# Expert blocks of 384 list slots instead of 512, and seven block inputs in the ring instead of five

**Profile.** One profiled execution on the slowest core, in us unless ns is written; L12 is line 12 of the kernel. 1 busy time (PEld: TensorE's weight loads), 2 busy tenths in 40 slices (PEclk: granted clock), 3 DMA queues, 4 the chain that ended last, 5 costly groups with the idle time before them and its releaser, 6 DMA issues.

```text
span 1089.9 us, 20994 instructions
## 1 busy us (share of the span) xinstructions
PE 892.0 (82%) x6059; PEld 714.4 (66%) x6059; DVE 797.5 (73%) x3228; ACT 678.1 (62%) x1923; POOL 597.1 (55%) x669
## 2 busy tenths in 40 slices
PE   3231259999979999999999999999999615999991
PEld 3121147777757888888778887787877514777771
DVE  6888738888847666667776677767777766888883
ACT  7221147777756877777777777677776304777771
POOL 1256625666665444454456754576756751666554
PEclk9655569999989999999999999999999856999996
DMA  9914726777645000000004000000000002777764
GB/s 325 353 43 143 286 77 228 239 243 261 206 142 192 2 2 2 2 2 2 1 2 170 17 12 2 2 16 17 11 2 17 26 30 75 239 238 245 265 220 145
DMA packets 58593, 122.67 MB, mean 113 GB/s; under 512 B 8296, under 2 KB 33264, under 8 KB 51568
## 3 DMA queue, kind: packets, MB, share of 16 engines
q1 hardware_dynamic: 47760, 100.38, 27.0%
q0 software_dynamic: 9984, 20.73, 5.6%
q10 hardware_dynamic: 736, 0.22, 0.1%
HBM read 77.67 MB, written 43.63 MB: 111 GB/s over the span
## 4 chain that ended last, share of the span: by engine, by line
PE 69%; DVE 14%; POOL 7%; issue 6%; ACT 2%; DMA 1%; POOLq 0%; DVEq 0%; SPq 0%; ACTq 0%
PE pair L791 9%; PE pair L809 9%; PE pair L843 7%; PE pair L820 7%; PE pair L731 4%; PE pair L732 4%; PE pair L733 4%; PE pair L700 3%; PE pair L702 3%; PE pair L701 3%; PE pair L711 3%; PE pair L712 3%; PE pair L719 3%; POOL pair_out L526 2%; POOL lists L518 2%
## 5 line engine op out<-in xcount | busy, mean ns | idle before, releaser
L573 POOL TENSOR_TENSOR big<-big,row_rec 128x256 f32<-128x256 f32 (+1 forms) x256 | 206.4, 828 | 224.0 <-DVE row_rec L1630 223.6
L1035 ACT ACTIVATE big<-xg_mem,neg_max 128x128 f32<-128x128 f32 (+1 forms) x512 | 226.8, 444 | 138.0 <-DVE neg_max L1571 138.0
L526 POOL DMA_INDIRECT pair_out<-yout_mem,row_i x184 | 189.5, 1030 | 154.7 <-DVE yout_mem L1499 111.0
L1571 DVE CUSTOM_DVE_ANT_0 xg_mem<-pair,later 128x128 f32<-128x128 f32 (+1 forms) x512 | 152.4, 354 | 82.5 <-PE pair L791 82.5
L518 POOL DMA_INDIRECT lists<-rec,pos_i x128 | 129.9, 1015 | 96.0 <-DVE pos_i L1256 61.7
L954 ACT ACTIVATE big<-pair,bias_at 128x512 f32<-128x512 f32 x184 | 126.8, 689 | 72.4 <-PE pair L702 68.4
L1480 DVE TENSOR_TENSOR ring_lo<-big,ring_hi 128x512 fp32r<-128x512 f32 x184 | 127.5, 694 | 53.1 <-ACT ring_hi L959 42.9
L791 PE MATMUL pair<-xg_mem 64*128 64x256 f32 (+1 forms) x1024 | 119.0, 351 | 0.5 <-DVE neg_max L1571 0.5
L791 PEld LDWEIGHTS pair<-xg_mem 64*128 64x128 f32 x1024 | 88.7, 187 | 39.8 <-issue 31.9
L843 PE MATMUL pair<-ident,big 128*128 128x128 f32 x768 | 106.6, 276 | 2.4 <-POOL big L573 2.3
L1035 ACT ACTIVATION_READ_ACCUMULATOR big<-xg_mem,neg_max 128x1 f32 x512 | 95.6, 187 | 0.0
(11 more groups left out here) (268 smaller groups left out, 2006.5 us busy)
## 6 DMA issues: line engine op xcount, KB each, us to landing
wring_mem<-wrec SPq DMA_DIRECT2D x46, 1024.0 KB, 6.9
lists<-empty SPq DMA_DIRECT2D x46, 264.0 KB, 5.1
xg_mem<-lists SPq DMA_DIRECT2D x46, 264.0 KB, 2.8
stage_mem<-pair_out SPq DMA_DIRECT2D x14, 512.0 KB, 7.5
wrec<-wring_mem SPq DMA_DIRECT2D x4, 1024.0 KB, 10.1
wrec<-att_w SPq DMA_DIRECT2D x4, 1024.0 KB, 11.1
pair_out<-yout_mem,row_i POOLq DMA_INDIRECT x184
x_tok<-in_x SPq DMA_DIRECT2D x4, 512.0 KB, 11.0
```

The source lines that it names most:

```text
L526: G.indirect_dma_start(pair_out[:, :], to, yout[n % 2][:, q, :], None).then_inc(y_stored[n % 2], 16)
L573: last = G.tensor_tensor(p_sb[k][:, :, cols], p_sb[k][:, :, cols], r, ALU.mult)
L1035: last = A(p_sb[k][:, j, cols], s_sb[k][:, j, cols], ACT.Exp, bias=neg_max[:, k, j, t:t + 1], scale=-1.0, accum_out=row_sum[:, k, j, t:t + 1])
L1571: last = V.tensor_tensor_reduce(s_sb[k][:, j, cols], s_bank[j][:, cols], later[:, cols], 1.0, 3e38, ALU.add, ALU.min, accum_out=neg_max[:, ...
```

**Timings so far.**

| what | before |
|---|---|
| time, median of 3 | 1092.05 us |
| profiled execution, its own time | 1091.99 us |
| its span | 1089.9 us |
| TensorE busy | 892.0 us (82%) |
| VectorE busy | 797.5 us (73%) |
| ScalarE busy | 678.1 us (62%) |
| GpSimd busy | 597.1 us (55%) |
| bytes moved by DMA | 122.67 MB |
| first expert blocks | about 143 to 300 us |
| second expert blocks | about 912 to 1062 us |

**Reference program.**

```python
# x: (16, 256, 128) f32, i.e. 4096 tokens; E = 8 experts, F = 512, top 2
def ffn(x):                       # expert layer ("MoE")
    routing_logits = -arccosh_distance(project(x @ Wp + bp), project(centroids))
    top_v, top_i = top_k(routing_logits, 2)
    comb = one_hot(top_i) * softmax(top_v)
    h = gelu(x @ W1[e] + b1[e])
    y = h @ W2[e] + b2[e]
    return sum(comb[e] * y)       # the reference computes all experts
x = x + 0.5 * ffn(layernorm(x))
x = x + attention(layernorm(x))   # causal, 16 heads of 64, low-rank kv
x = x + 0.5 * ffn(layernorm(x))
```

**Patch.** BLOCK becomes 384, so there are (8192 - 8) // 384 + 8 = 29 blocks (11,136 slots) in each layer. Every operation on a block is three quarters as wide, and there are three turns each way and three scatters in place of four. The division of the counts by 512, a shift by 9, becomes a shift by 7, a multiplication by 171 and a shift by 9: two more small VectorE operations for each routing group. The blocks' biases are made in two halves. The ring of block inputs holds 7, and the blocks after which a group's rows are fetched back are counted anew (from 18 and 22 of 23 to 22 and 27 of 29 for the fetches inside the loop).

```diff
-BLOCK = 512
+BLOCK = 384
...
-        h_hi = [ring_hi[:, k // 2, (k % 2) * HALF:(k % 2 + 1) * HALF] for k in range(HR)]
+        h_hi = [ring_hi[:, k // 2, (k % 2) * HALF:(k % 2) * HALF + BLOCK] for k in range(HR)]
...
-        h_f = [big[:, k * HALF:(k + 1) * HALF] for k in range(HR)]
+        h_f = [big[:, k * HALF:k * HALF + BLOCK] for k in range(HR)]
...
-        XR = 5
+        XR = 7
...
-        bias_one = xT_r[1][:, 0:BLOCKS * BCOLS * E].rearrange("p (j c) -> p j c", j=BLOCKS)
+        BIAS_BLOCKS = (BLOCKS + 1) // 2
+        bias_one = xT_r[1][:, 0:BIAS_BLOCKS * BCOLS * E].rearrange("p (j c e) -> p j c e", c=BCOLS, e=E)
...
-        yT_bank, h_bank, y_bank, xT_bank = bank[0], bank[2:5], bank[5:7], bank[7]
+        block_bank = [b[:, 0:BLOCK] for b in bank]
+        yT_bank, h_bank, y_bank, xT_bank = block_bank[0], block_bank[2:5], block_bank[5:7], block_bank[7]
...
-        GROUP_BLOCKS = [[(TOP * P * (t0 + m) - E) // BLOCK + E for t0, m in gs] for gs in BACK_GROUPS]
+        def begun(f, tile):
+            end = min(t0 + m for t0, m in TOKEN_GROUPS[f] if t0 + m >= tile)
+            return (TOP * P * end - E) // BLOCK + E
+        GROUP_BLOCKS = [[begun(f, t0 + m) for t0, m in gs] for f, gs in enumerate(BACK_GROUPS)]
...
                 link(V.tensor_scalar(blk_i[:, 0, :], cnt_new, float(BLOCK - 1), None, ALU.add))
+                link(V.tensor_scalar(blk_i[:, 1, :], blk_i[:, 0, :], 7, None, ALU.logical_shift_right))
+                link(V.tensor_scalar(blk_i[:, 0, :], blk_i[:, 1, :], 171.0, None, ALU.mult))
                 link(V.tensor_scalar(blk_i[:, 1, :], blk_i[:, 0, :], 9, None, ALU.logical_shift_right))
...
-                one = bias_one.rearrange("p j (c e) -> p j c e", e=E)
-                link(V.tensor_tensor(one, owner_is[:].unsqueeze(2).broadcast_to([P, BLOCKS, BCOLS, E]),
-                                     bias_sb[:].unsqueeze(1).broadcast_to([P, BLOCKS, BCOLS, E]), ALU.mult))
-                V.tensor_reduce(bias_at[:], one, AX.X, ALU.add).then_inc(owner_done, 1)
+                for j0 in (0, BIAS_BLOCKS):
+                    j1 = min(j0 + BIAS_BLOCKS, BLOCKS)
+                    one = bias_one[:, 0:j1 - j0, :, :]
+                    link(V.tensor_tensor(one, owner_is[:, j0:j1, :].unsqueeze(2).broadcast_to([P, j1 - j0, BCOLS, E]),
+                                         bias_sb[:].unsqueeze(1).broadcast_to([P, j1 - j0, BCOLS, E]), ALU.mult))
+                    last = V.tensor_reduce(bias_at[:, j0:j1, :], one, AX.X, ALU.add)
+                    if j0 == 0:
+                        link(last)
+                last.then_inc(owner_done, 1)
```

More of the change, by code:

```diff
@@ L50, in macaron_block @@
     LIST_TILES = sorted({m for gs in TOKEN_GROUPS for t0, m in gs})
-    assert QT == 2 and WIDE == 2 * HALF and FC == 4 and BLOCK == HALF and E == WT == 8 and PAIRS == 8 and D == P
+    assert QT == 2 and WIDE == 2 * HALF and FC == 4 and BLOCK == 3 * P and E == WT == 8 and PAIRS == 8 and D == P
     assert wq.shape == wuk.shape == wuv.shape == (D, WIDE) and WCOLS == WIDE
@@ L88, in macaron_block @@
         HR = 4
-        h_hi = [ring_hi[:, k // 2, (k % 2) * HALF:(k % 2 + 1) * HALF] for k in range(HR)]
-        h_lo = [ring_lo[:, k // 2, (k % 2) * HALF:(k % 2 + 1) * HALF] for k in range(HR)]
+        h_hi = [ring_hi[:, k // 2, (k % 2) * HALF:(k % 2) * HALF + BLOCK] for k in range(HR)]
+        h_lo = [ring_lo[:, k // 2, (k % 2) * HALF:(k % 2) * HALF + BLOCK] for k in range(HR)]
         work = sb("work", [P, 2 * WIDE])
         big = sb("big", [P, 2 * WIDE])
-        h_f = [big[:, k * HALF:(k + 1) * HALF] for k in range(HR)]
+        h_f = [big[:, k * HALF:k * HALF + BLOCK] for k in range(HR)]
         rec = sb("rec", [P, TILES, REC])
-        XR = 5
+        XR = 7
         xg_mem = sb("xg_mem", [P, XR, BQ, REC])
@@ L314, in macaron_block @@
         FIRST_LN = ADD_AT[0] + 1
-        assert FETCH_AT[1] < BLOCKS + W_BEHIND <= FETCH_AT[2] and ADD_AT[1] < BLOCKS <= ADD_AT[2] and GROUPS == 4
+        assert FETCH_AT[1] < BLOCKS + W_BEHIND and ADD_AT[1] < BLOCKS and GROUPS == 4
         LN_AT, X_AT, V0_AT, V1_AT = -4, 1, (5, 6), (PAIRS - 1, PAIRS)
```

**Outcome.** Change in run time: +2.8%.

The changed kernel takes 1122.82 us (median of 4 runs, 1122.30 to 1123.25) against 1092.07 us of the kernel before beside it. The ratio is 1.0281, with a 95% interval of 1.0263 to 1.0299: it is slower by 31 us, where 10 us less was forecast.

A forecast was written before the change was run, and what follows sets the result against it. TensorE was taken to bound the blocks: 13.5 us less there, 4 us added on the path and 2.5 us less in the tail sum to -12 us; with 2 us given back, 1082 us, range 1073 to 1097.

The forecast's parts named there:

- the sum is -12 us: Whole kernel: 13.5 us less in two layers' blocks, 4 us added on the path, 2.5 us less in the tail.
- 2 us given back: Expert blocks: 2 us returned for slips where the residual's fetches bring the DMA share, 0.87, near 1.
- The allowance: Expert blocks: 2 us set aside for slips where the residual's fetches come on top of a DMA share of 0.87.
- the strongest way to the other side: Expert blocks: 29 weight loads fill DMA, blocks take 5.4 us, kernel about 1102 us; chance of slower in all 0.22.
- the rival: Expert blocks: weights fill the DMA engines, 157 us per layer, about 1102 us; chance of slower in all 0.22.
- A block of 5.0 us: Expert blocks: 29 x 5.0 = 145 us per layer in place of 152, 13.5 us less in two layers.
- 0.9 us for six turns: Rest of an expert block beside its 24 matmuls: 1.2 us for eight turns falls to 0.9 with six.
- Added on the path: Routing groups: small VectorE operations, about 2 us; owner tables and halved biases, about 1 us per layer; 4 us in all.
- The tail loses two scatters: Kernel's end: two fewer scatters of about 1.03 us and their issue, -2.5 us.

**Why the prediction was wrong.**

1. **The forecast: TensorE bounds the blocks, the change makes each shorter, and the sum is -12 us, 2 us given back, 1082 us.** The kernel took 1122.8 us, 31 us more than before. The step that failed is a term that the sum does not have, for the ring of seven inputs. The longer ring moves the request for the finished rows two passes of the load loop later: it goes out in pass n + XR + 2, where n is the number of blocks that the rows need and XR the length of the ring, while VectorE's add of them stays at block n + 4. VectorE then stands in front of the add for 6.6 to 7.2 us, four times, TensorE behind it for 8 us, four times. With the request put back where the ring of five had it, blocks of 384 took 1093.2 us (29.6 us less); with nothing but the ring of seven, blocks of 512 took 1123.5 us in one run (31 us more). The prediction does not name the ring and put what is computed from its length at nothing. It could be read beforehand: the kernel before issued the request 12.8 us ahead of its add, and the rows that it fetched took about 8 us to land, so a request two blocks later could not be in time.

2. **The allowance: 2 us for slips where the fetches fill the DMA engines, and full DMA engines, with blocks of 5.4 us, as the strongest way to the other side, about 1102 us.** (Its own terms give 1092 + 10 + 4 - 2.5 = 1103.5.) The time did end on the other side, but not for this reason. The blocks ran at a DMA share of 0.78 to 0.82, where 0.87 was forecast, without waiting for weights, and at 1.00 over the 8.5 us in which the first fetched rows travelled. Loading only half of the weights' bytes took the share from 0.78 to 0.55 at 200 to 220 us and moved the time by 2.7 us of the 31, in one run; TensorE's four waits stayed 7.6 to 7.8 us long. The Trainium skill, in "Perfetto Trace Analysis", section "Identifying the Most-Contended Engine", calls DMA occupancy misleading, since there are 16 engines, and would have the HBM utilization used in its place. By that rule the share should not have carried the rival, and this case's trace agrees: a share of 0.78 to 0.82 with TensorE 98% busy.

3. **A block of 5.0 us: 24 matmuls at 0.172 us, and 0.9 us for six turns.** (These add up to 5.03; the rounding alone is 1.6 us over 58 blocks.) The matmuls are nearly right: 0.174 us between starts, 4.18 us for 24. The Trainium skill, in "TensorE: Matmul & The Clock Gate", section "Wait — 56ns, not 53.3ns?", gives columns / 2.4 GHz + about 2.5 ns between the starts of back-to-back matmuls at full clock, by which an estimate for 384 columns is 0.163 us; the trace has 0.174 here and 0.228 at 512 columns, so a little more each. The term that missed most is the rest: a block took 5.17 us, so 0.99 is left, against 6.60 - 24 x 0.228 = 1.13 before. It lost 0.14 us, not 0.3; over 58 blocks the block's time missed by 10 us in all. Ahead of the turn of an output stand two operations of ScalarE, the GELU of the step before and then the copy of the output, 0.58 + 0.57 us; before it was 0.69 + 0.68. The six matmuls that cover this shrank from 1.37 to 1.04 us, ScalarE's two operations only from 1.37 to 1.15, for each has a part that does not scale. So the wait grew by about 0.1 us and took back most of what the missing turn gave. From the last matmul ahead of the turn to the first one behind it, it is 0.74 us for three turns and was 0.80 for four. With the turn moved behind three more matmuls, on top of the early request, that distance is 0.42 us, a block takes 4.85 us and the kernel 1083.7 us (median of 4).

4. **Added on the path, about 4 us: counting operations and owner tables.** No such loss shows on the path. They are there (the division's two operations at 0.2 us each, the tables' two large operations 1.6 us each in place of 1.3 in the second layer), but in the first layer the first layer-1 matmul came at 149.9 us against 150.3, behind the scatters and the loads of the first inputs; from the end of the first layer to the start of the second it took 602.2 us against 602.9.

5. **The tail loses two scatters, -2.5 us.** From the last turn to the end it is 1.7 us shorter, with five scatters behind that turn instead of seven: right in kind, two thirds of the size.

Taken together: without the late request, the kernel with blocks of 384 takes 1.0005 times as long as with 512 (0.9987 to 1.0024), no difference that was measured. In that run's trace the first expert layer takes 3.9 us more than before and the second as long as before, 156.6 us. In the second the blocks give 1.8 us (29 x 5.17 = 150.0 in place of 23 x 6.60 = 151.8) and the two adds take 1.5 us of it back: they delay TensorE by 1.75 and 2.1 us in place of 1.15 each. The adds themselves are unchanged, 2.7 us of VectorE in both. Why the first layer loses 3.9 us while the second loses none was not isolated. It alone has turns and products of the attention between its last blocks, which do not shrink with the block, but the distances of its turns put most of the loss elsewhere: the three blocks that hold them exceed the pace by 3.3 us in place of 2.2, while the block of the second add and the one behind it exceed it by 3.4 us in place of 0.5.

**What to carry to other kernels.**

Before a ring is lengthened, look for every number that is computed from its length, and write down for each transfer how far ahead of its use it is issued, in blocks and in microseconds, against its landing time: here 12.8 us became 1.7, against 8.5. The late request cost so much here because VectorE, which waited for it, also had the splits behind it in its queue that TensorE needed. And when a block is cut, do not scale every operation with the width: here three quarters of the columns left TensorE's matmul 0.76 of its time, but ScalarE's operations 0.84, and the place where this showed was the one where TensorE waits for ScalarE once per block.

**What the runs showed of the hardware.**

- An engine that waits held everything behind it: VectorE's 6.8 us in front of one add became 8 us of TensorE, 9.4 of ScalarE and 11.2 of GpSimd. The Trainium skill, in "PSUM — Partial Sum Buffer", section "Engine vs sequencer instructions", calls these engines' queues strict FIFO, and this trace agrees: the split at 254.62 us, whose input ScalarE had finished by 248.2, ran only behind the waiting add.
- A hole costs more than its length. After 8 us of standing still TensorE's matmuls of 384 columns come 0.32 us apart instead of 0.174, for some 5 us: the windows are of the changed kernel, the first over the hole, the second behind its end, the third after that:

```profile
246.00:256.00 10.00, 2.05 (x13) 1.73 (x11) 3.88 (x7) 2.64 (x6) 0.09 (x1) 0.76 0.93 318
256.00:261.00 5.00, 5.00 (x17) 4.50 (x18) 4.61 (x16) 1.10 (x2) 4.26 (x5) 0.50 0.15 43
261.00:266.00 5.00, 5.00 (x31) 4.77 (x30) 3.40 (x10) 4.13 (x8) 4.22 (x5) 0.96 0.26 57
```

  The granted clock is 0.50 (1.2 GHz) in the second, then 0.96, nearly all at 2.4 GHz again.
- Two fetches of 512 KB, 1 MB in all, landed 8.3 to 8.9 us after the request in the changed kernel and 8.1 to 8.3 us with half of the weights' bytes. From 243.5 to 252 us, while the first pair travelled, the DMA share was 1.00 (305 GB/s) and 0.92 (258 GB/s).
